# 96-wide cross attention: the weighted sum of the block turned one step back is issued ahead of the step's scores

**Trace summary.** The page is one execution under the profiler, slowest core; times in us unless marked ns, Lnnn a source line. Parts: engine busy times, 40 slices in busy tenths (PEclk is TensorE's granted clock), DMA queues, the critical chain, the costliest instruction groups (busy, mean ns, idle before and its releaser), DMA issues.

```text
span 2246.3 us, 38773 instructions
## 1 busy us (share of the span) xinstructions
PE 2114.3 (94%) x15128; PEld 1495.6 (67%) x15128; DVE 1309.0 (58%) x2373; ACT 1191.6 (53%) x3220; POOL 384.4 (17%) x300
## 2 busy tenths in 40 slices
PE   6999999899899999999999988999999988999998
PEld 4666665555677777777765666666656666666665
DVE  5676761252577777777752656766723556666651
ACT  1456565471566666666642624565650631655654
POOL 5000100031221212121101650101000652001000
PEclk9999999999999999999999988999999998999999
DMA  3424211101000000000001024233100004242210
GB/s 91 92 51 91 61 41 39 52 1 31 21 22 12 11 22 22 12 21 1 1 1 49 1 60 98 53 70 81 41 2 32 1 21 91 51 100 53 64 28 8
DMA packets 21076, 89.92 MB, mean 40 GB/s; under 512 B 5882, under 2 KB 6686, under 8 KB 20510
## 3 DMA queue, kind: packets, MB, share of 16 engines
q1 hardware_dynamic: 20638, 87.25, 15.9%
q0 software_dynamic: 256, 0.19, 0.0%
HBM read 33.33 MB, written 0.41 MB: 15 GB/s over the span
## 4 chain that ended last, share of the span: by engine, by line
PE 76%; DVE 10%; ACT 6%; DMA 3%; issue 2%; SPq 1%; POOL 1%; ACTq 0%; DVEq 0%; POOLq 0%
PE PS L569 10%; PE PS L304 9%; PE PS L1045 9%; PE PS L1063 9%; PE PS L612 9%; PE PS L1030 6%; PE PS L477 5%; DVE mx L670 4%; ACT PT L635 3%; PE PS L328 3%; PE PS L508 3%; PE PS L489 3%; PE PS L480 2%; PE PS L755 2%; PE PS L775 1%
## 5 line engine op out<-in xcount | busy, mean ns | idle before, releaser
L670 DVE TENSOR_REDUCE mx<-PS 128x1 f32<-128x482 f32 (+1 forms) x936 | 562.4, 648 | 266.5 <-PE PS L477 170.4
L635 ACT ACTIVATE PT<-PS 128x400 f32<-128x400 f32 (+1 forms) x1152 | 503.5, 517 | 332.4 <-PE PS L569 331.9
L569 PE MATMUL PS<-Qbd,Kcat 128*128 128x400 f32 (+1 forms) x1152 | 403.4, 390 | 20.3 <-ACT PT L635 17.0
L477 PE MATMUL PS<-Kcat,Qbd 128*128 128x482 f32 (+1 forms) x864 | 368.2, 443 | 18.3 <-DMA Kcat<-kl 9.1
L569 PEld LDWEIGHTS PS<-Qbd,Kcat 128*128 128x128 f32 (+1 forms) x1152 | 213.5, 187 | 159.0 <-ACT PT L635 111.5
L1118 DVE TENSOR_REDUCE mx<-PS 128x1 f32<-128x482 f32 (+3 forms) x312 | 205.3, 658 | 151.6 <-PE PS L1045 150.9
L1086 ACT ACTIVATE P<-PS,shift 128x482 f32<-128x482 f32 (+1 forms) x288 | 189.4, 658 | 75.6 <-DVE shift L1122 75.6
L612 PE MATMUL PS<-PT,Vaug 128*32 128x200 f32 (+1 forms) x4608 | 227.8, 338 | 0.0
L1093 ACT ACTIVATE Ph<-PS 128x512 fp32r<-128x512 f32 (+4 forms) x312 | 178.9, 576 | 86.2 <-PE PS L1030 85.9
L1127 DVE TENSOR_TENSOR Pl<-PS,Ph 128x512 fp32r<-128x512 f32 (+4 forms) x312 | 205.3, 660 | 10.2 <-ACT Ph L1093 9.4
L477 PEld LDWEIGHTS PS<-Kcat,Qbd 128*128 128x128 f32 x864 | 164.5, 195 | 64.5 <-issue 24.9
(11 more groups left out here) (155 smaller groups left out, 2921.4 us busy)
## 6 DMA issues: line engine op xcount, KB each, us to landing
Kcat<-kh SPq DMA_DIRECT2D x192, 180.5 KB, 3.8
Kcat<-kl SPq DMA_DIRECT2D x96, 180.5 KB, 5.1
ctxT<-in_ctxT SPq DMA_DIRECT2D x24, 541.5 KB, 4.2
raw<-in_ctxN SPq DMA_DIRECT2D x8, 576.0 KB, 3.6
raw<-in_ctxT SPq DMA_DIRECT2D x8, 541.5 KB, 4.2
WF<-in_wf SPq DMA_DIRECT2D x1, 4096.0 KB, 12.3
W<-in_w SPq DMA_DIRECT2D x1, 2688.0 KB, 9.0
W<-in_w SPq DMA_DIRECT2D x1, 1664.0 KB, 7.9
```

What stands on the lines that cost most here:

```text
L477: last = pe.matmul(out, Qbd[r][:, t // 3, q0:q0 + 128], Kcat[r][:, t // 3, part], start=True, stop=True)
L569: pe.matmul(PS[0:TC[c], 4 + k % 3, 0:GQ], Kcat[po][:, g, TO[c]:TO[c] + TC[c]], Qbd[po][:, g, :], start=True, stop=True).then_inc(sem("st8" ...
L635: act.activation(pt_of(c)[0:TC[c], GQ * g:GQ * (g + 1)], PS[0:TC[c], 4 + k % 3, 0:GQ], ACT.Exp, scale=S8).then_inc(sem("exp8"), 1)
L670: dve.tensor_reduce(mx8[0:rows, u // 3, u % 3:u % 3 + 1], PS[0:rows, u % 3, 0:MC[u % 3]], AX.X, ALU.max).then_inc(sem("max_read8"), 1)
```

**Old kernel.**

| what | value |
|---|---|
| median of three runs | 2246.67 us |
| the three runs | 2244.6, 2246.67, 2251.06 us |
| profiled execution, its own time | 2248.16 us |
| span of the profiled execution | 2246.3 us |
| TensorE matmul (PE) busy | 2114.3 us, 94% |
| VectorE (DVE) busy | 1309.0 us, 58% |
| ScalarE (ACT) busy | 1191.6 us, 53% |
| GpSimd (POOL) busy | 384.4 us, 17% |
| mean granted TensorE clock | 0.97 |

**Reference program.**

```python
q = (x @ wq).reshape(B, S, HEADS, D_HEAD).transpose(0, 2, 1, 3)
k = (ctx @ wk).reshape(B, T, HEADS, D_HEAD).transpose(0, 2, 1, 3)
v = (ctx @ wv).reshape(B, T, HEADS, D_HEAD).transpose(0, 2, 1, 3)
attn = jnp.einsum('bhid,bhjd->bhij', q, k) * SCALE
attn = jax.nn.softmax(attn, axis=-1)
out = jnp.einsum('bhij,bhjd->bhid', attn, v)
out = out.transpose(0, 2, 1, 3).reshape(B, S, INNER)
return out @ wo + bo
```

**Change tried.** In TensorE's program, in each step, the block that issues the weighted sum of the block turned one step back (u = s - 15) is moved ahead of the one that issues the step's scores. Before, a step was: turning of block s - 14, scores s, sum of block s - 15. After, it is: turning, sum, scores. The programs of the other engines and all waits are as they were.

```diff
                     last.then_inc(sem("turned1"), 1)
-                if cur:
-                    i, g = s // 3, s // 12
...
-                    wait(pe, "exp1", gb, s - 3)
-                    q = slice(128 * (i % 4), 128 * (i % 4) + rows1(i))
-                    for a, (ql, cc) in enumerate(((Qh, ch), (Ql, ch), (Qh, cl))):
-                        last = pe.matmul(PS[0:rows1(i), bank1(b, s), 0:MC[s % 3]], ql[:, g % 2, q], cc[p][:, part1(s % 3)],
-                                         start=(a == 0), stop=(a == 2))
-                    last.then_inc(sem("scored1"), 1)
                 for bb, u in late(s, SUM, b, cur, prev, TURNS):
                     g, pieces = turn1(u)
...
                     wait(pe, "low1", bb + 1, u + 1)
...
                     last.then_inc(sem("pv1"), 1)
+                if cur:
+                    i, g = s // 3, s // 12
...
+                    wait(pe, "exp1", gb, s - 3)
+                    q = slice(128 * (i % 4), 128 * (i % 4) + rows1(i))
+                    for a, (ql, cc) in enumerate(((Qh, ch), (Ql, ch), (Qh, cl))):
+                        last = pe.matmul(PS[0:rows1(i), bank1(b, s), 0:MC[s % 3]], ql[:, g % 2, q], cc[p][:, part1(s % 3)],
+                                         start=(a == 0), stop=(a == 2))
+                    last.then_inc(sem("scored1"), 1)
```

More of the change, by code:

```diff
@@ L1066, in pe_iter1 @@
                     last.then_inc(sem("pv1"), 1)
+                if cur:
+                    i, g = s // 3, s // 12
+                    if s == 0:
+                        if b == 0:
+                            big_ready(pe, 2)
+                            warm(pe, 0, 12)
+                        wait(pe, "ctx_split", gb, 2)
+                    if s % 12 == 0:
+                        wait(pe, "q_split", gb, 2 * g + 2)
+                    wait(pe, "exp1", gb, s - 3)
[4 more added lines that the diff above has]
+                    last.then_inc(sem("scored1"), 1)
         def act_iter1(act, b, p, cur, prev, more):
```

**Predicted.** The prediction took TensorE to bound the 96-wide cross attention; 290 steps, each 1.24 us longer (3.04 instead of 1.80), add 360 us to 2247 us. Predicted 2607 us, range 2540 to 2680.

**Outcome.** The kernel now needs 15.7% more time.

| | before | after |
|---|---|---|
| median | 2245.64 us | 2597.28 us |
| range of four runs each | 2242.36 to 2251.06 us | 2595.22 to 2608.24 us |
| profiled span | 2246.3 us | 2594.5 us |
| mean granted TensorE clock | 0.97 | 0.965 |

The kernel is slower: ratio 1.1573, 95% interval 1.1542 to 1.1603, about 352 us. Both programs have 38773 instructions.

The account below looks back on a forecast made before the run.

Parts of the forecast that it names:

- Step 1: In the 96-wide cross attention TensorE is busy 69.92 of 70 us, so it bounds this stretch and added time is on the path.
- Step 2: In cross attention, Pl's delay, hidden under the next scores before, has only one block's turning (0.35 us) after the change.
- Step 3: In cross attention the next maximum waits for the delayed scores; without this feedback, held unlikely, only 157 us, 2404 us.
- Step 4: Cross attention steps with scores and a sum: 3.04 us instead of 1.80, 1.24 more in each of 290, 360 us.
- Step 5: In cross attention the granted clock, 1.00, could fall with TensorE about 60% busy; this was the margin above, to 2680 us.
- The way to a time that is not slower: On VectorE, Pl issued ahead of the maximum and done before the turning ends: time stays 2247 us; chance of same 0.02.

**Why the prediction was right.**

**The main cause.** In each step TensorE now waits for Pl ahead of the weighted sum, and VectorE makes that Pl only behind the maximum of the scores that TensorE issued just before. The scores of the next step stand behind the waiting sum. So scores, maximum, Pl, sum and next scores follow one another in a ring of 2.96 us, where TensorE's own work takes 1.80 us. TensorE's waits for Pl ahead of the sum are 255.1 us in 267 times, none longer than 1.2 us; the longest wait for Pl in the kernel before was 0.5 us. With the sum still ahead of the scores, but taking a block one step older (and a third buffer each for Ph and Pl), the time fell from 2597.28 us to 2262.43 us, beside 2247.68 us of the kernel before on that chip.

**Step 1, TensorE bounds the stage and loses what it waits: right.** In the kernel before it was busy for 69.92 of 70 us. Over the stage its idle time went from 2.84 to 266.75 us.

**Step 2, the margin that the scores gave is lost: right.** Before, Pl ended at 943.86 us while the scores from 943.46 us still ran. After, only the turning lies there, and the wait is 0.91 us in an ordinary step.

**Step 3, the delay feeds back: right.** Had each sum only come 0.54 us late, with nothing passed on to the next step, the loss would have been 157 us and the time 2404 us; the measured loss is 352 us. With half of the maximum left out (0.25 us less an operation) the time fell to 2523.49 us; the spans differ by 72.8 us, which is 290 x 0.25. With only the sum's third matmul waiting for Pl it fell to 2461.88 us. With Pl made ahead of the maximum on VectorE it fell to 2327.91 us, although TensorE's order was that of the changed kernel.

**Step 4, the sum of 3.04 us a step and 290 steps: right in size, in part by luck.** The trace has 2.96 us in an ordinary step. From Pl's end to the next scores the forecast was exact: it took 0.14 us to the sum and 0.70 for the sum, the trace has 0.05 and 0.79. What it had 0.08 us too long is the way from the scores' start to the maximum, 0.94 us, which was read where the scores followed the turning. There their second matmul comes 0.30 us after the first (941.66 to 941.96); behind the sum it comes 0.22 us after it (1004.35 to 1004.57), and the maximum after 0.86 us. The row of the kernel before:

```profile
941.96 0.38 PE L1045 MATMUL PS<-ch,Ql 96*128 96x482 f32 x1
```

The forecast also left out the shift reduction that stands between maximum and Pl in every third step; that step takes 3.12 us. These two misses cancel in part: the mean is (2 x 2.96 + 3.12) / 3 = 3.01 us, 1.21 more than before, and 290 x 1.21 = 351 us. Two more that the forecast did not have cancel as well. In 15 of the 290 steps TensorE also runs eight matmuls of L1018; such a step took about 2.7 us from scores to scores before (855.05 to 857.74) and takes about 2.95 us after (1019.47 to 1022.40), since these matmuls fill most of the gap; so it lost about 0.25 us and not 1.21, some 14 us less in all. About as much comes on top at the changes of batch, where the clock fell (step 5): a whole batch went from 73.2 us to 119.1 or 119.9 us, and 38 x 1.21 is 46.0. The forecast was 2607 us, the measured time 2597.28 us.

**Step 5, a lower clock as the reason for a longer time, up to 2680 us: it did fall, but only about once a batch, and cost little.** The granted clock of the stage went from 1.00 to 0.97. The changed kernel by stretches of 20 us, two of full steps and two at a change of batch, and a short stretch at a later change of batch:

```profile
920.00:940.00 20.00, 15.59 (x75) 11.70 (x74) 7.62 (x17) 6.67 (x18) 1.88 (x2) 0.78 0.00 0
...
960.00:980.00 20.00, 13.26 (x67) 9.41 (x66) 9.35 (x18) 8.02 (x19) 0.55 (x2) 1.00 0.00 1
...
1040.00:1060.00 20.00, 15.26 (x83) 11.93 (x82) 8.10 (x19) 6.65 (x18) 1.88 (x2) 0.85 0.00 1
...
1080.00:1100.00 20.00, 13.76 (x68) 10.01 (x69) 8.44 (x17) 8.14 (x20) 0.55 (x2) 1.00 0.00 0
```

```profile
1172.00:1174.00 2.00, 2.00 (x9) 1.24 (x9) 0.47 (x1) 0.59 (x1) 0.33 (x1) 0.50 0.00 0
```

In the full steps, gaps and all, the clock stayed at its upper level, 2.4 GHz. At a batch's end it was at the lower one, 1.2 GHz (0.50). TensorE had just turned the first small block there, after a full step with its gap; in the kernel before the same work ran without the gaps and the clock stayed at 1.00:

```profile
1169.29 0.59 PE L1030 MATMUL PS<-const,PT 64*128 64x64 f32 x6
1170.70 1.17 PE L1048 MATMUL PS<-Ph,nhl 82*96 82x512 f32 x2 [0.83 <-DVE Pl L1127]
```

A batch with less time at the lower level was hardly shorter. One operation that comes once a batch marks them:

```profile
824.63 0.52 PE L1014 MATMUL PS<-const,ob 64*96 64x64 f32 x4 [0.84 <-ACT ob L1077]
...
944.57 0.52 PE L1014 MATMUL PS<-const,ob 64*96 64x64 f32 x4 [0.85 <-ACT ob L1077]
...
1063.64 0.52 PE L1014 MATMUL PS<-const,ob 64*96 64x64 f32 x4 [0.84 <-ACT ob L1077]
```

The first of these two batches is 119.94 us long and the second 119.07. At half the clock for t us, the mean of a 20 us stretch falls by t / 40; so the stretches shown hold some 9 us (0.22 x 40) and 6 us (0.15 x 40) at 1.2 GHz, and about 3 us more at the lower clock went with 0.9 us. The next three batches repeat it: with 0.75, 0.83 and 0.74 in the stretch at their end they take 119.91, 119.05 and 119.92 us. Carried over to all batches, with about 55 us at the lower clock in the stage (0.03 x 925 x 2), that is an estimate of 15 us of the 352; it was not run by itself.

**The way to a time that is not slower** asked for Pl ahead of the maximum on VectorE. That order was run, and it did not restore the time in full: 2327.91 us. A longer way remains in every third step, from the last maximum over the shift, ScalarE's exponential and its copy Ph to Pl, and that step takes 2.75 us. In this point the forecast was too simple: it held that time to be 2247 us.

The Trainium skill, page "TensorE: Matmul & The Clock Gate", step-by-step part of "What happens when you issue a matmul", says that the queue pulls weight loads ahead but leaves matmuls in program order. The trace agrees: the scores do not read Pl, and still they started only at 1004.35 us, 0.79 us after the start of a sum (1003.56) before which TensorE had stood 0.91 us for Pl.

**What to carry to other kernels.**

In TensorE's program here, a matmul that waited held back all the matmuls behind it. So before two independent pieces of work are exchanged, ask which of them feeds the engine that the other waits for: the one that feeds it goes first. Where the producer makes its result only after it has worked on what the consumer issued last, a ring closes, and it has a length; add up its operations and hold the sum against the busy engine's work per step, and multiply the difference by the steps. To open such a ring, a longer distance (one more buffer, one more step back) did most here: it brought back 335 us of 350, and the exchange of two operations on VectorE 269.

**What was not expected of the hardware.**

TensorE's busy time rose by 81 us, from 2114.3 to 2195.5 us, for the same 15128 matmuls. From sum to turning TensorE's work is counted busy from 1003.56 to 1005.61 us, 2.05 us for what takes 1.80 us in an unbroken row. The 0.25 us between them are the end of the turning: it is recorded with 0.60 us (1005.01), but in the unbroken row the scores followed it after 0.35 us (941.31 to 941.66), so that the rest lay under its neighbour. Over 290 steps that would be 72 us, an estimate; matmuls at the lower clock, which are recorded longer (1.17 us for two of the sum at 1170.70, against 0.70), add to it. With the waits gone but the order kept (the block one step older), the busy time was 2122.0 us. The mean of the sum's Ph matmuls, which went from 398 to 437 ns, is not such a sign: in that run it was 434 ns with no wait at all, so it belongs to the order and not to the gaps. The idle time of 267 us therefore understates the loss of 352 us, by about the growth of the busy time. The Trainium skill, page "Trainium Kernel Development and Optimization", section "Performance Expectations", calls matmul busy time a bad measure of how close a kernel is to its limit, as matmuls are pipelined; the 81 us for no added work agree.
